# A graph attention layer: order of work in the first node groups and in the first steps of row block 0

**Trace summary.** How to read it: one execution, slowest core, us unless ns; L and a number is a source line. 1 busy time by engine, 2 the same in 40 slices (tenths; PEclk the granted TensorE clock), 3 DMA queues, 4 the chain that set the end, 5 groups by cost and what they waited for, 6 DMA issues and landing times.

```text
span 1496.2 us, 25761 instructions
## 1 busy us (share of the span) xinstructions
PE 1477.8 (99%) x6603; PEld 1224.6 (82%) x6603; DVE 1413.3 (94%) x1950; ACT 1363.4 (91%) x1899; POOL 1308.0 (87%) x568
## 2 busy tenths in 40 slices
PE   6999999999999999999999999999999999999998
PEld 5878888888888888888888888888888888888887
DVE  7879999999999999999999999999999999999996
ACT  7979989899889998899988998899988999889985
POOL 2569988899988999899998999889998999989995
PEclk9999999999999999999999999999999999999999
DMA  9367666565855577555765558556775557655682
GB/s 321 121 255 259 236 246 249 199 207 199 210 198 196 198 208 211 188 201 205 200 204 203 202 198 214 191 196 198 209 210 194 202 204 198 209 187 197 200 219 87
DMA packets 119581, 307.83 MB, mean 206 GB/s; under 512 B 34144, under 2 KB 52832, under 8 KB 119408
## 3 DMA queue, kind: packets, MB, share of 16 engines
q1 hardware_dynamic: 90112, 299.65, 57.7%
q0 software_dynamic: 29152, 7.37, 5.8%
q10 hardware_dynamic: 272, 0.26, 0.1%
HBM read 290.46 MB, written 25.20 MB: 211 GB/s over the span
## 4 chain that ended last, share of the span: by engine, by line
PE 98%; DVE 1%; DMA 1%; issue 0%; ACT 0%; DVEq 0%
PE psum L1107 31%; PE psum L1113 31%; PE psum L1109 31%; PE psum L1041 3%; PE psum L1031 1%; DMA x_sb<-x 1%; DVE stats L658 0%; PE psum L1063 0%; PE psum L1175 0%; DVE ring L793 0%; DVE ring L932 0%; DVE r_buf L798 0%; DVE ring L713 0%; PE psum L1149 0%; PE psum L1167 0%
## 5 line engine op out<-in xcount | busy, mean ns | idle before, releaser
L419 POOL TENSOR_TENSOR p_lo<-ring,p_hi 128x1024 fp32r<-128x1024 f32 x512 | 1246.2, 2488 | 124.4 <-ACT p_hi L562 116.6
L1107 PE MATMUL psum<-p_hi,node_hi 128*128 128x512 f32 x2048 | 798.6, 390 | 0.3 <-DVE ring L753 0.3
L1109 PE MATMUL psum<-p_hi,node_lo 128*128 128x512 f32 x2048 | 797.4, 389 | 0.0
L540 ACT ACTIVATE psum<-r_buf,neg_f,f 128x512 f32<-128x512 f32 x1022 | 753.3, 766 | 38.6 <-DVE ring L807 38.0
L807 DVE SCALAR_TENSOR_TENSOR ring<-psum,f,ring 128x512 f32<-128x512 f32 x1022 | 719.4, 746 | 48.6 <-ACT psum L540 36.0
L824 DVE TENSOR_TENSOR psum<-psum,ring 128x1024 f32<-128x1024 f32 x504 | 616.0, 1222 | 0.1
L562 ACT ACTIVATE p_hi<-ring 128x1024 fp32r<-128x1024 f32 x511 | 538.9, 1055 | 63.1 <-PE psum L1113 60.9
L1113 PE MATMUL psum<-p_lo,node_hi 128*128 128x512 f32 x2048 | 552.8, 389 | 1.6 <-POOL p_lo L419 1.6
L1113 PEld LDWEIGHTS psum<-p_lo,node_hi 128*128 128x128 f32 x2048 | 384.7, 188 | 82.0 <-POOL p_lo L419 2.1
L1107 PEld LDWEIGHTS psum<-p_hi,node_hi 128*128 128x128 f32 x2048 | 384.9, 188 | 80.9 <-issue 0.8
L1109 PEld LDWEIGHTS psum<-p_hi,node_lo 128*128 128x128 f32 x2048 | 384.9, 188 | 79.4
(11 more groups left out here) (93 smaller groups left out, 209.2 us busy)
## 6 DMA issues: line engine op xcount, KB each, us to landing
ring<-adj_t SPq DMA_DIRECT2D x256, 1024.0 KB, 4.7
x_sb<-x SPq DMA_DIRECT2D x16, 512.0 KB, 5.7
out<-ring SPq DMA_DIRECT2D x16, 512.0 KB, 3.0
out<-acc POOLq DMA_DIRECT2D x28, 256.0 KB, 4.5
r_buf<-r_rows SPq DMA_DIRECT2D x7, 512.0 KB, 5.5
ring<-x_plus_hw SPq DMA_DIRECT2D x1, 1024.0 KB, 5.2
out<-ring SPq DMA_DIRECT2D x3, 256.0 KB, 2.2
r_buf<-a SPq DMA_DIRECT2D x1, 256.0 KB, 3.8
```

Source lines behind the costliest of these rows:

```text
L419: nc.gpsimd.tensor_tensor(p_lo[:, k % LS, :], ring_f[:, k, :], p_hi[:, k % HS, :].bitcast(F32), ALU.subtract).then_inc(p_lo_ready, 1)
L540: nc.scalar.activation(psum[:, W0 + half, :], r_buf[:, row, half * 512:(half + 1) * 512], ACT.Relu, bias=neg_f1[:, bass.ts(jt, 1)], scale= ...
L1107: nc.tensor.matmul(psum[:, bank, :], node_hi[:, jt, features(bank)], p_hi[:, jt % HS, columns(bank)], start=(jt == 0), stop=False)
L1109: nc.tensor.matmul(psum[:, bank, :], node_lo[:, jt, features(bank)], p_hi[:, jt % HS, columns(bank)], start=False, stop=False)
```

**Old kernel.**

| what | value |
|---|---|
| median time, of 3 runs | 1497.95 us (1497.63 to 1498.64) |
| the profiled execution: its time, its span | 1497.93 us, 1496.2 us |
| busy, TensorE / VectorE / ScalarE / GpSimd | 1477.8 / 1413.3 / 1363.4 / 1308.0 us |
| chain that ended last: TensorE, VectorE, DMA | 98%, 1%, 1% |
| 0 to 22.3 us: TensorE busy | 10.66 us |
| 22.3 to 84 us: TensorE busy | 61.70 us |
| 84 to 93 us: TensorE busy, granted clock | 6.95 us, 0.99 |
| 93 to 120 us: TensorE busy, granted clock | 26.96 us of 27.00, 0.94 |
| 120 to 1480 us: TensorE busy, granted clock | all, 1.00 |

**Computes.**

```python
h = jnp.maximum(_layernorm(x, axis=-1), 0.0)
node = h
hw = node @ W
s1 = hw @ a[:256, 0]
s2 = hw @ a[256:, 0]
e = leaky_relu(s1[:, None] + s2[None, :], negative_slope=0.01)
e = where(adj > 0, e, -9e15)
att = softmax(e, axis=1)
out = x + hw + att @ node
```

**Modification.** In the node stage the statistics of a group are interleaved with the scales of the group before it from group 2 on; TensorE turns both pairs of group 0 and then makes both of its products, and turns the first pair of group 1 behind them; ScalarE makes the high part of group g behind the turned copies of group g, not that of group g + 1. In the attention stage steps 0 and 1 are worked in halves of 512 columns by ScalarE and GpSimd; ScalarE takes the weights of steps 1 to 3 from the factors in PSUM, and VectorE copies them out after masking step 3; the last group's products are taken after step 0; in block 0 the sums run three steps behind the masks, with the lag made up in the last eight steps; TensorE does the high products of all four banks ahead of the low ones in steps 0 and 1. The four reductions that make `fold` move from steps 4 to 7 into the last node groups, and `fold` gets a buffer of its own; `row_sums` and `second_pass` lie in other buffers.

```diff
--- before.py
+++ after.py
@@ -93,17 +93,16 @@
         var_eps = sb("var_eps", [P, 2, G], F32)
         std = sb("std", [P, 2, G], F32)
         denom = sb("denom", [P, 2, NC], F32)
-        row_sums = sb("row_sums", [P, TB, 2], F32)
+        fold = sb("fold", [P, P], F32)
         lowest = sb("lowest", [P, NC], F32)
         found = sb("found", [P, NC], F32)
         partial = sb("partial", [P, NC], F32)
-        too_low = sb("too_low", [P, 2], F32)
-        second_pass = sb("second_pass", [P, 1], I32)
+        too_low = sb("too_low", [P, 3], F32)
+        second_pass = too_low[:, 2:3].bitcast(I32)
         psum = ctx.enter_context(nc.psum_tensor("psum", [P, 8, 512], F32))
 
         turned_acc = acc[:, :, :].rearrange("p t (k f) -> p t k f", f=P)
         drained = acc[:, :, :].rearrange("p t f -> p (t f)").rearrange("p (c f) -> p c f", f=FQ)
-        fold = tmp[:, :, :].rearrange("p s t -> p (s t)")
         ring_f = ring[:, :, :].bitcast(F32)
         xh_kept_dram = nc.dram_tensor("x_plus_hw", [N, F], F32, kind="Internal").ap()
         xh_dram = xh_kept_dram.rearrange("(t p) f -> p t f", p=P)
@@ -138,6 +137,7 @@
         ones_square = p_hi[:, HS - 1, 0:P]
         node_sums = sums_sb[:, 0:F]
         rows = acc[:, :, :]
+        row_sums = found[:, 0:2 * TB].rearrange("p (t o) -> p t o", o=2)
 
         x_loaded = [sem(f"x_loaded{s}") for s in range(XS)]
         xh_stored = [sem(f"xh_stored{s}") for s in range(XS)]
@@ -172,6 +172,7 @@
         r_ready = sem("r_ready")
         r_copied = sem("r_copied")
         half_hi_ready = sem("half_hi_ready")
+        half_lo_ready = sem("half_lo_ready")
         row_loaded = [sem(f"row_loaded{slot}") for slot in range(2)]
         adj_loaded = [sem(f"adj_loaded{u}") for u in range(U // 2)]
         w_ready = sem("w_ready")
@@ -411,6 +412,15 @@
                 if last:
                     done.then_inc(lo_ready, 1)
 
+            def first_lows(step):
+
+                for half in range(IH):
+                    columns = slice(half * 512, (half + 1) * 512)
+                    pool.wait_ge(half_hi_ready if half == 0 else p_hi_ready, step + 1)
+                    nc.gpsimd.tensor_tensor(p_lo[:, step, columns], ring_f[:, step, columns],
+                                            p_hi[:, step, columns].bitcast(F32), ALU.subtract)\
+                        .then_inc(half_lo_ready if half == 0 else p_lo_ready, 1)
+
             def low(step, k, free=True):
 
                 pool.wait_ge(p_hi_ready, step + 1)
@@ -430,7 +440,10 @@
                 for k in range(U):
                     if first and k == LS - 1:
                         pool.wait_ge(last_h_ready, PG)
-                    low(b * T + k, k, not first or k >= LS)
+                    if first and k < 2:
+                        first_lows(k)
+                    else:
+                        low(b * T + k, k, not first or k >= LS)
                 if first:
                     for half in range(2):
                         for k in range(U):
@@ -504,8 +517,7 @@
                 copy_turned(g, 1, ahead == 0)
                 if ahead >= 3:
                     root(g + 3, s + 3)
-                if ahead >= 1:
-                    high_node(g + 1, (s + 1) % XS)
+                high_node(g, s)
 
             root(0, 0)
             nodes(0, 0, False)
@@ -513,11 +525,15 @@
             root(1, 1)
             copy_turned(0, 1)
             nodes(1, 1, False)
+            root(2, 2)
             high_node(0, 0)
-            root(2, 2)
+            copy_turned(1, 0)
+            nodes(2, 2, False)
             root(3, 3)
+            copy_turned(1, 1)
             high_node(1, 1)
-            for s in range(1, XS):
+            root(4, 4)
+            for s in range(2, XS):
                 group(s, s, free=(s + 1 >= XS))
             with act.Fori(1, NI - 1) as i:
                 for s in range(XS):
@@ -541,21 +557,24 @@
                                          bias=neg_f1[:, bass.ts(jt, 1)], scale=f2[:, bass.ts(jt, 1)])\
                         .then_inc(w_ready, 1)
 
-            def first_weights():
-
-                for half in range(IH):
+            def first_weights(step, half):
+
+                if step == 0:
                     act.wait_ge(r_ready, 2 + half)
-                    nc.scalar.activation(psum[:, W0 + half, :], psum[:, S0 + half, :], ACT.Relu, bias=neg_f1[:, 0:1],
-                                         scale=f2[:, 0:1]).then_inc(w_ready, 1)
-
-            def high(step, k, free=True, first=False):
-
-                if first:
-                    act.wait_ge(t_ready[0], 1)
-                    nc.scalar.activation(p_hi[:, 0, 0:512], ring_f[:, 0, 0:512], ACT.Relu).then_inc(half_hi_ready, 1)
-                    act.wait_ge(t_ready[1], 1)
-                    nc.scalar.activation(p_hi[:, 0, 512:IB], ring_f[:, 0, 512:IB], ACT.Relu).then_inc(p_hi_ready, 1)
-                    return
+                else:
+                    act.wait_ge(t_ready[half], step)
+                nc.scalar.activation(psum[:, W0 + half, :], psum[:, S0 + half, :], ACT.Relu,
+                                     bias=neg_f1[:, step:step + 1], scale=f2[:, step:step + 1]).then_inc(w_ready, 1)
+
+            def first_highs(step, half):
+
+                columns = slice(half * 512, (half + 1) * 512)
+                act.wait_ge(t_ready[half], step + 1)
+                nc.scalar.activation(p_hi[:, step, columns], ring_f[:, step, columns], ACT.Relu)\
+                    .then_inc(half_hi_ready if half == 0 else p_hi_ready, 1)
+
+            def high(step, k, free=True):
+
                 act.wait_ge(t_ready[1], step + 1)
                 if free:
                     act.wait_ge(step_done, step - (HS - 1))
@@ -574,16 +593,27 @@
 
             def block_of_rows(b, row, first=False, last=False):
                 if first:
-                    first_weights()
-                for k in range(U):
+                    for half in range(IH):
+                        first_weights(0, half)
+                    for half in range(IH):
+                        first_highs(0, half)
+                    for half in range(IH):
+                        first_weights(1, half)
+                    first_weights(2, 0)
+                    for half in range(IH):
+                        first_highs(1, half)
+                    first_weights(2, 1)
+                    for half in range(IH):
+                        first_weights(3, half)
+                    high(2, 2, False)
+                    high(3, 3, False)
+
+                    act.wait_ge(r_copied, IH)
+                    weights(4, 4, row)
+                for k in range(4 if first else 0, U):
                     n = b * T + k
-                    if first and k == 0:
-                        high(0, 0, first=True)
-
-                        act.wait_ge(r_copied, IH)
                     weights(n + 1, k + 1, row)
-                    if not (first and k == 0):
-                        high(n, k, not first or k >= HS)
+                    high(n, k, not first or k >= HS)
                 if not first:
                     act.wait_ge(denom_ready, 2 * b)
                     with act.Fori(1, 1 + NC // U) as q:
@@ -722,28 +752,43 @@
                     nc.vector.tensor_tensor_reduce(out=products[:, 2 * k + s, :], in0=wx[:, k, 0:F],
                                                    in1=a_row[:, s, :], scale=1.0, scalar=0.0, op0=ALU.mult, op1=ALU.add,
                                                    accum_out=wx[:, k, F + s:F + s + 1]).then_inc(wx_ready, 1)
-            statistics_and_variance(1, 1)
-            scales(1, 1)
-            statistics_and_variance(2, 2)
-            statistics_and_variance(3, 3)
-            scales(2, 2)
+            def statistics_among_scales(g, s, loaded, later=0, between=None):
+
+                dve.wait_ge(x_loaded[s], loaded)
+                for k in range(G):
+                    last = statistics(g, k)
+                    if k == G - 1:
+                        last.then_inc(stats_done, 1)
+                    if k >= later:
+                        scale_step(g - 1, (s + 3) % XS, k - later)
+                if between is not None:
+                    take_h(*between, 0)
+                for n in range(G - later, 5):
+                    scale_step(g - 1, (s + 3) % XS, n)
 
             def group(g, s, stored=None, loaded=None, ahead=4):
 
 
                 take_h(g, s, 0, stored)
                 if ahead >= 4:
-                    dve.wait_ge(x_loaded[s], loaded)
-                    for k in range(G):
-                        last = statistics(g + 4, k)
-                        if k == G - 1:
-                            last.then_inc(stats_done, 1)
-                        scale_step(g + 3, (s + 3) % XS, k)
-                    scale_step(g + 3, (s + 3) % XS, G)
+                    statistics_among_scales(g + 4, s, loaded)
                     variance(g + 4, s)
                 elif ahead == 3:
```

(101 more changed lines are left out.)

**After the run.** New time over old: 1.033, so slower.

The changed kernel took 1547.54 us (median of 6, 1546.63 to 1548.76) beside 1498.29 us for the kernel before: a ratio of 1.033 with a 95% interval of [1.0319, 1.0341], or 49 us slower. Forecast was 1496.1 us.

What follows compares the result with a forecast made beforehand. TensorE was taken as the limit from the first products to the block end, except in the first groups (-1.0 us) and the hand-over (-0.8 us): sum -1.8 us, 1496.1 us, range 1494.3 to 1497.8.

Steps and rivals of the forecast that it cites:

- Elsewhere the folds and roundings move inside slack: Outside the first groups and the hand-over to row block 0, moved folds and roundings were given no term in the sum.
- strongest counter-case: Block 0: ring slots refilled about 4.7 us later; if long landings fall there in every loop, VectorE stalls, about 1501.5 us.
- Slower: Whole kernel: the outcome of a time more than 0.2% above the kernel before, given a chance of 0.10.
- First groups: Start of node stage: product (1,1) starts near 21.0 us, not 22.27, about 0.3 us lost again; estimate -1.0 us.
- Hand-over from the node stage to row block 0: Steps 0 to 5 of block 0: the 1.64 us wait for step 0's low part shrinks by halves; estimate -0.8 us.

**Why the prediction was wrong.**

**The main cause.** The kernel became 49 us slower because its TensorE program grew by 200 instructions ahead of the loop over the row blocks, which put the start of that loop in a bad place. TensorE's instructions come in blocks, one packet of the instruction queue (16.4 KB, about 250 instructions, counted as 256 here) for each. The loop is 1614 instructions long, 6.3 blocks. By this count it now starts 1 to 10 instructions ahead of the edge of a block and reaches into eight blocks in place of seven, and TensorE's instructions were fetched anew in every pass: 67 packets where there had been 21. After each of the five jumps back TensorE stood 4.8 us, then 2 us more after a single product for want of the next instruction, and went at half clock (1.2 GHz) for the next five microseconds; each pass lost 44 products' time, 10 us. This is shown from both sides by moving the loop alone, with instructions ahead of it that only wait on conditions already met. With ten of them the changed kernel took 1498.15 us with 22 packets, with seventy 1497.9 us. The kernel before, its loop moved by the same 200 instructions and nothing else, took 1560.45 us with 67 packets, and moved by 210 instructions 1511.87 us with 22 (the waits themselves delay these two by about 13 us; one run each). No part of the new order of the work is needed for the loss.

**The step of the prediction that failed.** It summed durations and waits of the stretches where the instructions changed and took all else as staying at TensorE's pace. "Elsewhere the folds and roundings move inside slack" left out that instructions are fetched too. The first pass of TensorE's node loop, unrolled ahead of it, got no term in the sum and no reason why it should have none; through the place of the later loop it cost the 49 us. The profile before held the hint: 21 packets of 16 KB on the instruction queue and, from 430 to 1310 us, none at all, while TensorE ran round a loop of 6.3 blocks. So the loop ran from what is kept at the engine, and the prediction did not ask how much room was left.

**The range and the strongest counter-case.** The forecast was 1496.1 us, 1494.3 to 1497.8, and its slow case was late refills of the adjacency ring, because the sums run three steps behind in block 0, at 1501.5 us. That did not happen to any size that matters: VectorE waited for the adjacency once, 0.7 us. Slower was right in sign only: the reason was another, and the loss was 49 us where this case gave 3.5 us.

**First groups, forecast 1.0 us faster.** TensorE's steady chain of products was to start 1.3 us earlier, with 0.3 us lost again. The gain at its first product, that of the second pair of group 1, was larger than forecast (19.95 us, forecast 21.0 us, before 22.27 us). ScalarE began the nodes of group 1 only 0.1 us later than before (13.34 against 13.21 us), where their scales had been put 0.7 us later, and those of group 2 came 1.8 us earlier (17.24 against 19.02 us). But little of the gain was kept: where the maximum of s2 is turned the changed kernel was 0.8 us ahead (82.88 against 83.69 us); with its loop moved by seventy instructions it was 0.05 us ahead (83.64 us), by ten 0.2 us behind (83.91 us). So the term is between 0.8 us won and 0.2 us lost, and the part lost again was underrated. What makes the spread stays open. It is not the length of the first products alone: the 16 of group 0 spanned 5.06, 5.61 and 4.84 us in the three, shortest in the one that came last, and there TensorE waited 1.7 us for ScalarE's copies of the turned nodes, 0.8 us in the changed kernel.

**Hand-over from the node stage to row block 0, forecast 0.8 us faster** (the end of step 5 put at 108.9 us where it had been 109.6 us, which is 0.7 us). It gave 1.1 us in each: from the turned maximum to the start of step 6 the kernel before took 25.92 us, the changed one 24.81 us, and 24.78 us with its loop moved by seventy and by ten instructions. The wait of 1.6 us for the first low part is gone, as forecast. But the masking of step 5, put at about 102.3 us and so no earlier than before, began at 100.8 us in place of 102.2 us; counted from the turned maximum it came 0.5 us earlier, so less of the gain was taken back than forecast. The clock did not fall there in the changed kernel (granted clock 1.00 from 93 to 120 us, 0.94 before).

**A term that was left out.** In block 0 VectorE's row sums now run three steps behind the masks and must be caught up in the last eight steps. The price was seen with the loop moved by seventy instructions. Five steps ahead of the end of block 0 the masking began 1.2 us earlier than in the kernel before (243.80 against 245.02 us); two sums more than steps follow, of 1.2 us each, and the copying of the accumulator banks began 0.4 us later than before (266.01 against 265.58 us). TensorE waits 1.2 us for it at the start of block 1, which it did not before. That takes back what the hand-over gave. With the loop out of its bad place (moved by seventy instructions) the changed kernel is neither faster nor slower: ratio 1.0, interval [0.9991, 1.0009]. A forecast of 1.8 us less would have been too good by that much even without the fetches.

**What stays open.** Eight blocks touched did not refetch in every pass: with the loop moved by 150 instructions in the kernel before, which leaves 18 to 27 of its instructions in the eighth block, three jumps of five did, at 6.7 us each, and without the second gap (1525.42 us in one run, 20 us over an estimate of 1505 us, drawn between the kernel before moved by 100 instructions, 1499.94 us, and by 210, 1511.87 us). With 68 to 77 instructions in the eighth block all five did, at 10 us each. Nine packets in each such pass are the eight blocks and one ahead of them; that a block is asked for ahead before the jump, sometimes in time to displace the loop's first and sometimes not, would fit both numbers but is only argued. That a block is 256 instructions, and not another number near 250, was not varied either; the packets of 16.4 KB and their number are all that the runs say of it.

The Trainium skill, "Runtime: NRT & Kernel Launch", section "Instruction fetch mechanics", gives TensorE a first-in-first-out store of 128 KiB, eight blocks of 256 instructions. The traces agree in this: with seven blocks touched nothing was fetched from 430 to 1310 us of the kernel before; with eight touched all were fetched again, in every pass with the loop's start 1 to 10 instructions ahead of an edge and in three of five with it 51 to 60 ahead. The Trainium skill, in the same section, also has it that the store is only two blocks: "A taken branch whose target isn't in the current 2-page window forces a DMA fetch of the target page before execution can continue". By that rule the kernel before, which jumps back over 6.3 blocks, would have stalled at each jump too; its 21 packets show that it did not, and the measurement decides.

**What to carry to other kernels.**

Before trusting a change to a looped kernel, look at the instruction queues of the page: packets that rise by a like number for every jump back (nine here), and engine gaps under "issue" at the loop's first instructions, were the signs here that the loop no longer fitted where it lay. Such a loop, 6.3 blocks of instructions in this case, is sensitive to instructions added ahead of it on that engine, even in code that runs once; ten harmless instructions were enough to move it to a good place. And the size of the effect can be had from two runs of the old kernel: one with its loop moved by as many instructions as the change adds, and one moved ten further, since the added instructions cost time themselves (1560.45 and 1511.87 us here).

**What the runs showed of the hardware that had not been expected.**

- A shift of ten instructions in code that is run once was worth 49 us of 1547: 1547.54 us against 1498.15 us.
- A pass that refetches cost 10 us with the loop's start right ahead of an edge, in two gaps of 4.8 and 2 us and a stretch at half clock behind them, and 6.7 us with its start 51 to 60 instructions ahead of it.
- The profile put 18.9 us of the 34.1 us of these gaps down to a rounding of ScalarE. Against that spoke that the rounding was of step 3 where TensorE needed step 0, that ScalarE itself stood for 7.35 us just after it, waiting for TensorE, and the packets.
- A wait instruction of TensorE whose conditions are already met cost 0.11 us: with 100 of them TensorE's first transpose came at 12.5 us, with 200 at 23.5 us.
